# Dense feed-forward stages by chunks, with the next attention's opening inside them

## The diff under test

- The dense feed-forwards are unrolled and go by chunks. Feed-forward 0 takes chunk 0 for all 20 experts, then chunks 1 to 3 for each expert; feed-forward 2 takes tiles 0 to 3 for all four pairs of matrices, then tiles 4 to 15. Each weight is loaded twice; feed-forward 0 keeps a ring of four loads, up and down matrices in one.
- The opening of the next attention (layers 1 and 3) is put inside: statistics and queries of chunk 0, and the `max` jobs, two or three in a unit. The queries of chunks 1 to 3 become `xturn` and `xquery` jobs in the first group of the first iteration, and GpSimd's work on them goes there too.
- Attention 2 opens when four tiles' answers of feed-forward 1 are added: chunk 0 is normalized, projected and split between the answers of the other tiles. Keys of groups 1 to 3 are loaded later.
- In feed-forwards 1 and 3 the weights of the places are computed after the tokens of the places, and the matmul for those stands earlier. The ring of answers has 6 buffers instead of 8. Fences at the ends of stages 0 to 2 of the feed-forwards are gone.

```diff
-RING = 8
+RING = 6
+AHEAD = (1, 3)
@@ side_schedule
+    if g == 0 and first and queries:
+        for d in range(1, NQ):
+            slots[3 * d] += [("xturn", d, 0), ("xturn", d, 1)]
+            slots[3 * d + 1].append(("xquery", d, 0))
+            slots[3 * d + 2].append(("xquery", d, 1))
+def dense_units(L):
+    if L == 0:
+        return [(e, c) for chunks in ([0], [1, 2, 3]) for e in range(20) for c in chunks]
+    return [(i, t) for tiles in (range(TPQ), range(TPQ, NT)) for i in range(4) for t in tiles]
+def early_jobs(L, hpg):
+    at = {0: dict(aggr=20, root=21, norm=22, turn=24, query=26, split=28, first=33, per=2),
+          2: dict(aggr=16, root=17, norm=18, turn=20, query=22, split=25, first=30, per=3)}[L]
+    jobs, slots = side_prologue(hpg), {}
+    for n, job in enumerate(jobs):
+        slots.setdefault(at["first"] + n // at["per"], []).append(job)
+    return at, slots
@@ SyncE, dense stages
+                def load_matrices(n):
+                    ring = 4 if L == 0 else 2
+                    if n >= ring:
+                        sp.wait_ge(s_y, wf.at() + used_by(n - ring))
+                    if L == 0:
+                        sp.dma_start(WUS[n % 4 // 2][:, n % 2 * 512:(n % 2 + 1) * 512], A["expert0"][n % 20])\
+                          .then_inc(s_wx[n % 4], 16)
+                    else:
+                        sp.dma_start(WUS[n % 2][:], A["we2"][n % 4]).then_inc(s_w[n % 2], 16)
-                    with sp.Fori(1, items // 2) as i:
...
+                    for n in range(ring, queries):
+                        load_matrices(n)
+                    first_queries(L + 1)
+                    for n in range(queries, rows):
+                        load_matrices(n)
+                    store_max_rows(L + 1, 0)
+                    for n in range(rows, loads):
+                        load_matrices(n)
@@ SyncE, after feed-forward 1
-                    for t in range(RING):
-                        load_answers(t)
-                    load_constant_rows(2)
-                    for g in range(NG):
-                        load_keys(sp, 2, g)
-                    for t in range(RING, NT):
-                        sp.wait_ge(s_ix, ix0[L] + 2 * (t - RING + 1))
-                        load_answers(t)
+                    for t in range(NT):
+                        if t >= RING:
+                            sp.wait_ge(s_ix, ix0[L] + 2 * (t - RING + 1))
+                        load_answers(t)
+                    load_constant_rows(2)
+                    load_keys(sp, 2, 0)
@@ GpSimd, attentions 1 and 3
+                if L in AHEAD:
+                    for d in range(1, NQ):
+                        pool.wait_ge(s_xt, xt.at())
+                        xt.step()
+                        normalize_chunk(d, XNC)
+                        if d > 1:
+                            split_queries()
+                            split_queries()
+                        if d == 1:
+                            clear_wide()
+                    split_max_rows()
+                    split_queries()
+                    split_queries()
@@ VectorE
+                if L in (0, 2):
+                    early = attention_jobs(L + 1)
+                    at, slots = early_jobs(L, ATT[L + 1]["hpg"])
+                    for n in range(units):
+                        if L == 2:
+                            add_pair(n)
+                        early[2](slots.get(n, []), 0)
+                        if L == 0 and n > 0:
+                            add_unit(n - 1)
+                        early_part(at, n)
...
-                    fetched(L)
+                    fetched(L, 0, 4)
+                    variances(0, TPQ)
+                    fetched(L, 4, 5)
+                    deviations(0, TPQ)
+                    normalize_chunk(0)
+                    fetched(L, 5, 11)
+                    split_first_query()
+                    fetched(L, 11, 13)
+                    split_first_query()
+                    fetched(L, 13, NT)
+                    variances(TPQ, NT)
+                    deviations(TPQ, NT)
@@ TensorE
+                def up_unit(n):
+                    e, c = dense_units(0)[n]
...
+                    pe.wait_ge(s_hr, hr.at(1))
+                    hr.step()
+                    for k in range(2):
+                        last = mm(PS[:, n % 2, :], up[:, k, :], xnT[:, k, c * Q:(c + 1) * Q], start=k == 0, stop=k == 1)
+                    last.then_inc(s_h, 1)
+                def down_unit(n, lag):
...
+                    for i in range(TPQ):
+                        pe.wait_ge(s_yf, yf.at(2))
+                        yf.step()
+                        mm(PS[:, 2 + yj[0] % 3, 0:D], HTS[n % 2][:, 0, i * P:(i + 1) * P], weight_slot(load)[1],
+                           start=True, stop=True).then_inc(s_y, 1)
+                    for n in range(len(dense_units(L))):
+                        if L == 0:
+                            up_unit(n)
+                        else:
+                            pair_unit(n)
+                        if n == at["turn"]:
+                            turn_chunk(5, lambda i: XNC[:, i, :])
+                        if n == at["query"]:
+                            first_queries()
+                        if n == at["first"]:
+                            begin_maxima(L + 1)
+                        for job in slots.get(n, []):
+                            early[1](job)
+                        if L == 0 and n > 0:
+                            down_unit(n - 1, 1)
@@ end of each feed-forward, every engine
-                fence(pe, fences)
+                if L == 3:
+                    fence(pe, fences)
```

More of the change, by code:

```diff
@@ L67, in chunk_of, with side_schedule @@
     return [n * i // parts for i in range(parts + 1)]
-def side_schedule(g, hpg, first, last):
+AHEAD = (1, 3)
+def side_schedule(g, hpg, first, last, queries=False):
     units = hpg * TPQ
@@ L368, in build @@
         s_w = [sem(f"s_w{i}") for i in range(2)]
+        s_wx = [sem(f"s_wx{i}") for i in range(4)]
         s_h = sem("s_h")
@@ L594, in _ @@
                 load_queries(L, (0, 2), 2)
+            for L in range(4):
+                a = ATT[L]
+                dh, pw, hpg = a["dh"], a["pw"], a["hpg"]
+                if L not in AHEAD:
+                    first_queries(L)
+                if L == 2:
+                    for g in range(1, NG):
+                        load_keys(sp, 2, g)
                 if L == 0:
@@ L601, in _ @@
                     store_max_rows(L, 0)
[L602 to L605, removed]
+                if L not in AHEAD:
+                    for d in range(1, NQ):
+                        for m in range(2):
+                            store_query_parts(d, m)
+                if L == 2:
                     store_max_rows(L, 0)
@@ L624, in iteration @@
                             spread_reciprocals()
+                        if L in AHEAD and first and g == 0:
+                            for d in range(1, 3):
+                                for m in range(2):
+                                    store_query_parts(d, m)
                         if not (last and g == NG - 1):
                             store_max_rows(L, (g + 1) % NG)
+                        if L in AHEAD and first and g == 0:
+                            for m in range(2):
+                                store_query_parts(3, m)
                 iteration(0, True, False)
@@ L689, in next_keys @@
                         store_key_parts(u)
-                items = f["EA"] if L != 2 else 4
                 if L in (0, 2):
-                    for par in range(2):
-                        load_expert(par, par)
+                    ring, queries, rows, loads = (4, 27, 39, 40) if L == 0 else (2, 7, 8, 8)
+                    for n in range(ring):
+                        load_matrices(n)
                     next_keys()
-                    with sp.Fori(1, items // 2) as i:
[L697 to L704, removed]
+                    for n in range(ring, queries):
[5 more added lines that the diff above has]
+                    for n in range(rows, loads):
+                        load_matrices(n)
+                    wf.step((20 if L == 0 else 4) * NT)
                 elif L == 1:
@@ L758, in _ @@
                                      X[:, c * TPQ:(c + 1) * TPQ, :]).then_inc(s_out, 16)
-                fence(sp, fences)
+                    for t in range(NT):
+                        if t >= RING:
+                            sp.wait_ge(s_ix, ix0[L] + 2 * (t - RING + 1))
+                        load_answers(t)
+                        if t >= RING and (t - RING) % TPQ == TPQ - 1:
+                            store_result((t - RING) // TPQ)
+                    for c in range((NT - RING) // TPQ, NQ):
+                        store_result(c)
+                if L == 3:
+                    fence(sp, fences)
             sp.wait_ge(s_out, 16 * NQ)
@@ L836, in _, with clear_wide @@
             for L in range(4):
```

(198 more changed lines are left out.)

648 lines of the change are left out of this document (289 added, 359 removed).

## The program it belongs to

```python
# layer norm, no affine; y is the context (1601 x 192)
x = x + attention_L(layernorm(x), y)     # 16 heads of 16 (layers 0, 1, 3), 8 heads of 32 (layer 2)
x = x + ffn_L(layernorm(x))
# attention: softmax over 1601 keys, then Wo
# ffn 0: 16 experts 256->128->256, silu, combine weights from a top-4 choice, and a shared expert
#        (4 slices of 128), all computed densely
# ffn 1: 8 experts 256->1024->256, gelu, top-2, by gathered tiles of 128 places (39 tiles)
# ffn 2: 8 matrices 256->256, top-2 weights, dense
# ffn 3: a shared gated expert (352 wide), and 16 gated experts with 320 places each, top-2
```

## Where the time went without the edit

| | before |
|---|---|
| time, median of 3 (lowest to highest) | 3974.86 us (3974.2 to 3976.17) |
| the profiled execution: time, span | 3966.67 us, 3964.9 us |
| mean granted TensorE clock | 0.952 |
| busy: TensorE, VectorE, ScalarE, GpSimd | 92%, 64%, 49%, 17% |
| HBM read, written | 123.93 MB, 40.84 MB |

### Profiler output for the unedited kernel

The page is one execution under the profiler, slowest core; times in us unless marked ns, Lnnn a source line. Parts: engine busy times, 40 slices in busy tenths (PEclk is TensorE's granted clock), DMA queues, the critical chain, the costliest instruction groups (busy, mean ns, idle before and its releaser), DMA issues. The chain is left out here.

```text
span 3964.9 us, 51571 instructions
## 1 busy us (share of the span) xinstructions
PE 3634.5 (92%) x17554; PEld 1586.3 (40%) x17555; DVE 2535.3 (64%) x5339; ACT 1936.7 (49%) x2351; POOL 689.4 (17%) x976
## 2 busy tenths in 40 slices
PE   5999999799889999977998599999797999998997
PEld 2333333456533333324665233332442333332564
DVE  5888887544588888834223555554467888885523
ACT  2677777412237777752333144444203777777111
POOL 4300000300130010014221401010403000001143
PEclk8999999899989999988999699999798999999998
DMA  7100000320010000025002300000411000001134
GB/s 137 41 18 18 14 18 6 68 43 19 15 45 18 17 14 18 9 68 192 30 30 59 100 18 18 17 18 6 86 20 49 18 14 18 17 11 44 40 125 137
DMA packets 132064, 163.82 MB, mean 41 GB/s; under 512 B 38315, under 2 KB 111645, under 8 KB 129681
## 3 DMA queue, kind: packets, MB, share of 16 engines
q1 hardware_dynamic: 121712, 135.08, 12.0%
q0 software_dynamic: 10144, 26.08, 3.4%
HBM read 123.93 MB, written 40.84 MB: 42 GB/s over the span
## 5 line engine op out<-in xcount | busy, mean ns | idle before, releaser
L1372 DVE TENSOR_REDUCE mx<-ps 128x1 f32<-128x400 f32 (+1 forms) x3584 | 1814.5, 566 | 434.2 <-PE ps L2019 422.5
L1101 ACT ACTIVATE probs<-ps,zero_col 128x1024 f32<-128x1024 f32 (+1 forms) x1040 | 1111.1, 1111 | 577.3 <-PE ps L2048 577.2
L2019 PE MATMUL ps<-k_stack,q_stack 97*128 97x400 bf16 (+1 forms) x3584 | 1089.4, 341 | 69.2 <-issue 27.6
L2048 PE MATMUL ps<-q_stack,k_stack 100*128 100x512 bf16 (+2 forms) x3328 | 1055.4, 381 | 5.4 <-ACT probs L1101 5.4
L2062 PE MATMUL ps<-probs,v 128*32 128x512 f32 (+2 forms) x5824 | 890.9, 607 | 0.2 <-ACT probs L1101 0.2
L2019 PEld LDWEIGHTS ps<-k_stack,q_stack 97*128 97x128 bf16 x3584 | 291.4, 97 | 1057.8 <-DVE mx L1372 663.1
L1101 ACT ACTIVATE probs<-ps,mask_col 128x1024 f32<-128x1024 f32 (+1 forms) x416 | 439.8, 1110 | 153.6 <-PE ps L2048 153.6
L2048 PEld LDWEIGHTS ps<-q_stack,k_stack 100*128 100x128 bf16 (+2 forms) x3328 | 324.1, 100 | 346.7 <-ACT probs L1101 63.2
L1479 DVE SCALAR_TENSOR_TENSOR x_res<-ps,comb,x_res 128x256 f32<-128x256 f32 x336 | 148.9, 483 | 155.1 <-PE ps L2267 155.0
L2062 PEld LDWEIGHTS ps<-probs,v 128*32 128x32 f32 (+2 forms) x5824 | 140.1, 111 | 258.4 <-issue 252.9
L872 POOL TENSOR_TENSOR o_t<-o_sum,recip_wide 128x512 f32<-128x512 f32 x32 | 40.8, 1274 | 738.7 <-DMA recip_wide<-row_recips 738.7
(11 more groups left out here) (285 smaller groups left out, 2851.2 us busy)
## 6 DMA issues: line engine op xcount, KB each, us to landing
q_stack<-q_parts SPq DMA_DIRECT2D x384, 64.0 KB, 2.3
q_parts<-qk_part SPq DMA_DIRECT2D x32, 384.0 KB, 2.5
w_up<-in_up SPq DMA_DIRECT2D x17, 704.0 KB
k_stack<-k_parts SPq DMA_DIRECT2D x48, 200.1 KB, 10.3
k_stack<-k_parts POOLq DMA_DIRECT2D x48, 200.1 KB, 18.1
k_parts<-qk_part SPq DMA_DIRECT2D x24, 384.0 KB, 2.9
w_all<-in_up SPq DMA_DIRECT2D x8, 1024.0 KB, 12.2
w_all<-in_down SPq DMA_DIRECT2D x8, 1024.0 KB, 12.7
```

Of the source, the lines that this page charges most:

```text
L1101: act.activation(PR[pair[0] % 4][0:r, :, :], PS[0:r, 2 * b:2 * b + 2, :], ACT.Exp, bias=mask_col[0:r, k:k + 1] if L == 3 else zero_col[0:r ...
L1372: ins = dve.reduce_max(MX4[g % 2][:, u, c:c + 1], PS[:, bank, 0:CK[c]], AX.X)
L2019: last = mm(PS[:, bank, 0:CK[c]], QS[g][0:97, slot_of(j), qt * P:(qt + 1) * P], KS[0:97, (g * hpg + j) * nsub, CKO[c]:CKO[c] + CK[c]], sta ...
L2048: last = mm(PS[0:r, b + i, :], KS[0:rows, (g * hpg + jj) * nsub + sub, k * P:k * P + r], QS[g][0:rows, slot_of(jj) + sub, :], start=sub == ...
```

## Timing with the edit

Run time went down by 1.8%.

The changed kernel takes 3903.1 us (median of 4 runs, 3901.89 to 3907.36), the kernel before 3974.53 us in the same comparison: ratio 0.9824, 95% interval 0.9807 to 0.9841.

What follows compares the result with a forecast made beforehand. TensorE was taken to bound nearly all of the kernel, except at the openings of attentions two to four. Nets of -42, -28, -40 and -12 us summed to -122, so 3852 us, range 3815 to 3895 us 8 times in 10.

Steps and rivals of the forecast that it cites:

- 122 us forecast: Whole kernel: the predicted total gain, from second, fourth and third openings plus entries and fences, giving 3852 us.
- The first feed-forward pays 21 us, 15 for 88 maxima and 6 for queries: First feed-forward, holding the second opening's work: TensorE pays 15 us for 88 maxima and 6 for first queries; net -42 us.
- The forecast's 0.17: First feed-forward: TensorE price in us per maxima job, taken from 2675 matmuls in 450 us of the second attention.
- the 80 that were forecast: Second opening, ahead of the second attention: its 80 us, where TensorE is not full, move into the dense stage ahead.
- The other query chunks cost 17 us each in the first iteration: First iteration of attentions two and four: matmuls (14.4 us) and transposes of three query chunks add 17 us.
- the soft spot: First iteration: GpSimd, busy 44.7 us in the second opening, has to normalize and split there; named as the forecast's weakness.
- The third feed-forward pays 27 us for maxima and 5 for splits: Third feed-forward, holding the fourth opening's work: 30 units cost 27 us more, splits 5, queries 17; net -28 us.
- The third opening gives 40 us: Ahead of the third attention: opening after four tiles and loading one group of keys instead of four saves 40 us.
- Entries and fences give 12 us: Sparse entries and fences: earlier index work at the entries and the fences save 12 us.
- The way to the slower side: First feed-forward: 40 weight loads each holding TensorE 4 us lose 160 us, giving 4012 us; slower was given 0.04.

## Review

### Why the prediction was wrong in size

The direction was right and the sum was too large: 122 us forecast, 71 measured (63 in the profiled executions). The main cause of the measured gain is that openings and entries, in which TensorE stood idle, got shorter: in the profiles 11.7 and 11.1 us net at the two merged openings (those ahead of the second and fourth attention, now inside the first and third feed-forward), 21.5 at the third opening and its attention, 22.0 at the three entries (from an attention's last scores to the first matmuls of the second, third and fourth feed-forward). The main cause of the shortfall is what the merged work costs at its new place, most of all in the first feed-forward, which grew by 45.7 us where 21 were forecast: transfers that now meet each other, and an order on VectorE that stops TensorE.

- *The first feed-forward pays 21 us, 15 for 88 maxima and 6 for queries.* This step failed, and it is the largest miss. From its first up matmul (the product with an expert's first matrix) to the end of its last down matmul the stage grew from 294.5 to 340.2 us, by 45.7. A maxima job cost 0.34 us, not 0.17, so 88 cost 30 us and not 15: with three banks for the answers, a unit's fourth down matmul waits for the first add, and VectorE did two reductions of 0.57 us ahead of that add. With the adds put first the job cost 0.17 us and the stage with its opening fell by 17.8 us. The forecast's 0.17 was the mean of all matmuls of an attention, whose shapes take 0.13 to 0.22 us each; that it fits a maxima job's own time is partly luck.
- *The same sum had nothing for weights.* This is the other half of that miss: each of the first 20 units needs its own 256 KB, and the load for the fifth came 10.9 us late. In all TensorE waited 18.1 us for weights (8.8 before). After the two long waits, of 10.9 and 5.6 us, it ran at the lower of its two clock levels (granted clock 0.50 from 801.0 to 804.7 us; four up records took 3.78 us instead of 1.88), which cost 6 us (3 before). With the next attention's key loads held back until the first chunk was through, the waits for weights were gone and the stage with its opening fell by 24.6 us, so the waits and the slow clock after them came from the keys and not from the ring of four by itself. An estimate for the 45.7 us from these rows: 30 us for maxima, 12 more than before for weights, and 3 left for the queries. The seam behind the stage, from its last matmul to the first scores, fell from 78.9 to 2.2 us, about the 80 that were forecast.
- *The other query chunks cost 17 us each in the first iteration.* Right: the attentions took 19.3 and 16.9 us more. GpSimd, called the soft spot, did not hold the iteration.
- *The third feed-forward pays 27 us for maxima and 5 for splits.* This failed too, by 15 us: the stage grew by 46.7 us (113.2 to 159.9). Maxima were not priced too low: 18 units at 2.35 us and 8 at 2.81 instead of 1.72, about 20 us for 26 of the 30 units. The term left out was waiting: 10.4 us for the third pair of weights, about 2 us of slow clock behind that wait, and 4.9 us ahead of the first maxima. Two buffers now cover 8 units of 1.7 us where they covered 32, but that alone did not make the wait: the 512 KB load took 17.2 us to land beside the next attention's keys, and with these held back such loads took 3.4 to 3.9 us and TensorE waited for none. Nothing was gained by that here: one wait of 18.7 us ahead of the first maxima stood in place of the 10.4 and the 4.9, as the keys now fell together with the first query parts, and the stage with its opening took 163.3 us against 161.3.
- *The third opening gives 40 us.* This step failed as well: it gave 20.2 (21.5 with its attention). The wait for the first chunk did shrink, from 37.4 to 17.0 us (by the earlier opening or by the keys out of its way, no run tells), but a new one of 21.6 us stood before the first scores. The keys of groups 1 to 3 were moved and not removed: 18 loads of 200 KB now went out on SyncE's queue just ahead of the query parts of chunks 1 to 3, GpSimd waited 14.6 us for a store to land, and the maxima stood last in SyncE's order. With two of the three groups of keys moved behind the maxima the opening shrank by 10.1 us and GpSimd's wait was gone; with the maxima moved forward instead, ahead of the stores of the last two chunks, it shrank by 9.4 us.
- *Entries and fences give 12 us.* They gave 22, and 9.7 of it not by the index work and fences that the forecast named. A wait for constants that VectorE no longer makes before the routing of the second feed-forward accounts for them: with this one line put back the entry took 85.9 us instead of 76.2. The rest, 4.1 there, 2.4 and 5.8 at the other two, was not taken apart, so what the fences and the order of the index work gave is not shown.
- *The way to the slower side, 40 weight loads of the first feed-forward that each hold TensorE for 4 us, 160 us in all.* The mechanism was real and small: 3 of the loads held TensorE, for 18.1 us. One more wait of this kind, of 10.4 us, stood in the third feed-forward.

SyncE's timeline at the third opening in the changed kernel (start in us, us, line, transfer): the keys, the query parts, and last the maxima.

```profile
2182.61 8.57 SPq L457 DMA_DIRECT2D k_stack<-k_parts  x18
2191.22 28.30 SPq L523 DMA_DIRECT2D q_parts<-qk_part  x6
2219.57 0.39 SPq L583 DMA_DIRECT2D m_parts<-m_part  x1
```

Of the shortfall in the profile (59 us), 30 lie at the first feed-forward with the second attention, 17 at the third with the fourth attention, 18.5 at the third attention, and 3.3 between the start and the last scores of the first attention; the entries gave 10 back. The 3.3 us are unexplained; this stretch took 712.4 to 715.6 us over all runs with the change and 710.2 before. Each edit was run by itself, and what they give together was not measured.

The Trainium skill, "DMA: Bandwidth & Descriptors", section "Queues, rings and completion order", says that each DMA engine takes turns between the queues that have work, packet by packet, and its rules for kernel authors say that spreading transfers over issuing engines brings no bandwidth. By that rule keys issued by GpSimd slow weights issued by SyncE. The traces agree that they did, though none shows the turns of the packets. In the changed kernel between 760 and 870 us the weight loads took 2.6 us to land in the median (the last figure of a line) and the keys 19.3. But the three weight loads issued among the keys or right behind them, at 783.4, 786.8 and 790.3 us, took 17.7, 20.2 and 22.6 us, and the first of them let TensorE go only at 801.1:

```profile
k_stack<-k_parts POOLq DMA_DIRECT2D x24, 200.1 KB, 19.3
w_up_s<-in_expert SPq DMA_DIRECT2D x18, 256.0 KB, 2.6
```

```profile
801.11 3.78 PE L2476 MATMUL ps<-xn_t,w_up_s 128*128 128x512 f32 x4 [10.86 <-DMA w_up_s<-in_expert]
```

### What to carry to other kernels

Work laid into a stage that is bound elsewhere has three prices: its own time on the bounding engine, the results of the stage that now queue behind it on its own engine (a ring of three banks for four answers made that a stop of the bounding engine here), and the transfers that fall together. Price the last two from the rows: how many buffers cover how many us of work, and which transfers of the new neighbours are in flight then. A bulk load that is moved needs a place where nothing small and urgent follows it; and look at every wait ahead of a stage's entry, since one line without use for the first steps held 9.7 us here.

### What the runs showed of the hardware

- A store of 384 KB, 2.5 us in the median, took 13 us to land when 3.6 MB of key loads had been issued just before it on the same queue (issued at 2191.2 us, GpSimd released at 2204.3), and 18.1 us beside keys of another queue, with a 512 KB weight load issued just before it.
- A 512 KB weight load took 17.2 us to land while 4.9 MB of keys from the other queue were in flight, and 3.4 to 3.9 us with the keys held back.
- After 10.9 us without matmuls TensorE's next records took twice their time (3.78 us for four, 1.88 later) at a granted clock of 0.50, the lower of its two levels; this added about 3 us to the wait. After a wait of 1.6 us four records took 1.98 us, at a granted clock of 1.00.
- bf16 matmuls of 400 columns between fp32 ones cost 0.17 us each once the adds stood first, the same as in the full attention (two of them from 1301.60 to 1301.95 us); the change of type costs nothing that can be seen here.
